# Attention context turned in 32x32 squares on VectorE, output projection one step later, high/middle/low parts made by GpSimd alone

## The chip, the cores and the metric

The kernel runs on one core of one Trainium2 chip. The metric is device time in microseconds of one execution; three executions of the kernel before gave 1026.07, 1026.64 and 1026.84 us, so the median is 1026.64 us.

## The reference, cut to what matters

```python
x = L0_attn_u                                              # 16 sequences, 256 positions, 128 features
x = x + _layernorm(long_convolution(_layernorm(x)))        # by FFT
x = x + _layernorm(_L0_ffn_ref(_layernorm(x), ...))
# _L0_ffn_ref: 6 nodes; node c takes queries, keys and values from earlier nodes
q = ew[c, 0] * (nodes[in_q] @ We[eq] + be[eq])             # k, v likewise, with ew[c, 1], ew[c, 2]
o = _mha(q, k, v, Wq[c], Wk[c], Wv[c], Wo[c])              # 8 heads of 16; softmax(qh kh / 4) vh, then @ wo
nodes[c] = act_w[c] * o + q
```

The scores are large (Wq and Wk carry factors near 200), so the row maximum has to be subtracted before exp, and the scores need nearly fp32 accuracy although they are computed with bf16 matmuls.

## The kernel before

After a stage of about 115 us (`prepare`: the convolution, the first two norms, and the folding of We into Wq, Wk, Wv with their biases) `attend` runs 96 units, one for each node and sequence (`UNITS = NODES * BATCH`). It is a software pipeline written out by hand: step s works on unit s (projections), s-1 (values), s-3 (scores and their row maxima), s-4 (maxima to rows), s-5 (shifted scores, exp, first half of the values product) and s-6 (second half, context, output projection, residual). Every step has eight slots, one for each head; in slot h each engine's stream holds what `pe_step`, `act_step` and `dve_step` list under that h. Each engine works strictly in the order of its stream and waits on semaphores. In each slot TensorE computes the scores of one head into `bank_a` (`pe_scores`, L678) and the shifted transposed scores of another unit's head into `bank_b` (`pe_shifted`, L690); VectorE reduces `bank_a` to row maxima (`dve_max`, L830) and ScalarE exponentiates `bank_b` (`act_exp`, L770). Both banks have two buffers, so TensorE can be at most two heads ahead.

The accuracy comes from parts: q and k are split into three bf16 numbers (hi, mid, lo). The hi part is ScalarE's (`act_hi`, L779 and L781), the rest is VectorE's (`dve_rest`, L841 and L844), mid and lo are GpSimd's (`pool_split`, L889 and L891). SyncE saves the parts to DRAM (L925, L927) and loads them back stacked into 112 partitions (L934). The row maxima are split in the same way by GpSimd (`pool_split_max`, L898 to L904), turned by TensorE (`pe_shift_rows`, L711, called "m"), copied by ScalarE (L788) and sent by a DMA from ScalarE's queue (`send_shift_rows`, L793) into three more rows of the stack, which the shifted scores of the next step read.

The context comes transposed out of the values product (`pe_values`, L702, two halves of four heads into `bank_c`). ScalarE copies it to SBUF (L803), TensorE turns it (job "t1", L723), VectorE takes reciprocals of the sums and multiplies (L858, L862), TensorE turns it back ("t2", L727), ScalarE copies (L808), TensorE applies the output projection ("o", L730) and VectorE adds the residual (L880); all of this is within one step. Projections and turns share three PSUM banks in rotation (`bank_j`; `bank_free` waits until the job three places earlier has been read). The order of jobs is that of the dictionary `JOBS`. After the last unit `last_norms` does the closing norms and stores.

Of the kernel before, what the change touches and what calls it, by code (L numbers as in the profile page):

```python
# [8 lines left out]
ALU = mybir.AluOpType  # L9
# [3 lines left out]
P = 128  # L13
# [10 lines left out]
PAIRS = 7  # L24
STACK = PAIRS * DH
SHIFT = 3
HALF = HEADS // 2
V_LAG, A_LAG, M_LAG, B_LAG, E_LAG = 1, 3, 4, 5, 6
LAST_STEP = UNITS - 1 + E_LAG
# [44 lines left out]
def build(nc, u, k, skip, ew, act_w, We, be, Wq, Wk, Wv, Wo, ln_g, ln_b, dft, out):  # L74
    ctx = ExitStack()
    with ctx:
# [16 lines left out]
        b_v = sb("b_v", [P, NODES, D])  # L93
# [97 lines left out]
def prepare(nc, v):  # L191
# [7 lines left out]
    w_q, w_qh, w_kh, w_v, w_o, b_q, b_k, b_v = (v[n] for n in ("w_q", "w_qh", "w_kh", "w_v", "w_o", "b_q", "b_k", "b_v"))  # L199
# [6 lines left out]
    with ExitStack() as c:  # L206
# [11 lines left out]
        b_rep = sb("b_rep", [P, NODES, P])  # L218
# [25 lines left out]
        wk_turned, be_written, be_ready, bkv_ready, rep_ready = sem("wk_turned"), sem("be_written"), sem("be_ready"), sem("bkv_ready"), sem("rep_ready")  # L244
# [97 lines left out]
        def scale_biases(dve):  # L342
# [10 lines left out]
            dve.wait_ge(bkv_ready, FOLDS)  # L353
            for n in range(NODES):
                nc.vector.tensor_scalar(b_rep[:, n, :], ones[:, :], b_kv[:, 2 * n + 1:2 * n + 2], None, ALU.mult).then_inc(rep_ready, 1)
# [18 lines left out]
        def _(dve):  # L374
# [16 lines left out]
            for r in range(1, ROUNDS - 1):  # L391
# [16 lines left out]
                if r >= 2:  # L408
                    g = r - 2
                    row_variances(n_1, dve, g, tiles(x1g, g), add_y)  # L410
                    row_scales(n_1, dve, g)
            dve.wait_ge(bias_written, 2)
            nc.vector.tensor_copy(b_k[:, :], fold_out[:, 2 * D:2 * D + NODES]).then_inc(bias_ready, 1)
            nc.vector.tensor_copy(b_v[:, 0:4, :], fold_in[:, :].rearrange("p (n d) -> p n d", d=D)).then_inc(bias_ready, 1)
            nc.vector.tensor_copy(b_v[:, 4:6, :], fold_out[:, 0:2 * D].rearrange("p (n d) -> p n d", d=D)).then_inc(bias_ready, 1)
# [64 lines left out]
        def _(pe):  # L480
# [15 lines left out]
            for r in range(ROUNDS):  # L496
# [57 lines left out]
                if r == ROUNDS - 2:  # L554

                    pe.wait_ge(bkv_ready, FOLDS)
                    pe.wait_ge(rep_ready, NODES)
                    for n in range(4):
                        last = nc.tensor.matmul(fold_in[:, n * D:(n + 1) * D], b_rep[:, n, :], w_kv[:, 2 * n + 1, :], start=True, stop=True)
                    last.then_inc(bias_written, 1)  # L560
                    pe.wait_ge(w_drained, FOLDS)
                    for n in range(NODES):
                        nc.tensor.matmul(fold_out[:, 2 * D + n:2 * D + n + 1], w_kv[:, 2 * n, :], b_kv[:, 2 * n:2 * n + 1], start=True, stop=True)
                    for n in range(4, NODES):
                        last = nc.tensor.matmul(fold_out[:, (n - 4) * D:(n - 3) * D], b_rep[:, n, :], w_kv[:, 2 * n + 1, :], start=True, stop=True)
                    last.then_inc(bias_written, 1)


def attend(nc, v):
# [6 lines left out]

    node, ident, ident16 = v["node"], v["ident"], v["ident16"]
    w_q, w_qh, w_kh, w_v, w_o, b_q, b_k, b_v = (v[n] for n in ("w_q", "w_qh", "w_kh", "w_v", "w_o", "b_q", "b_k", "b_v"))
    scratch, ks, values, zeros = v["scratch"], v["ks"], v["values"], v["zeros"]
    with ExitStack() as c:  # L580
# [8 lines left out]
        neg_max = [sb(f"neg_max{i}", [P, HEADS * TILES]) for i in range(2)]  # L589
# [3 lines left out]
        ctx_t = sb("ctx_t", [P, 2, SEQ])  # L593
        recip = sb("recip", [P, TILES * HEADS])
        ctx_n = sb("ctx_n", [P, TILES, HEADS, DH])
        ctx_nt = sb("ctx_nt", [P, SEQ])
        bank_a = [ps(f"bank_a{i}", [P, 512]) for i in range(2)]
# [14 lines left out]
        pv_done, ctx_drained = sem("pv_done"), sem("ctx_drained")  # L612
        hi_ready = {"qh": sem("q_hi_ready"), "k": sem("k_hi_ready")}
        mid_ready = {"qh": sem("q_mid_ready"), "k": sem("k_mid_ready")}
# [4 lines left out]
        recip_ready = sem("recip_ready")  # L619
# [4 lines left out]
        def bank_of(job, u):  # L624
            return bank_j[((u + JOBS[job]) * len(ORDER) + ORDER.index(job)) % 3]

        def bank_free(pe, job, s):

            at = s * len(ORDER) + ORDER.index(job)
            for turn in range(at - 3, -1, -3):  # L630
# [38 lines left out]
        def pe_scores(pe, u, h):  # L669
# [5 lines left out]
            if n >= 2:  # L675
                pe.wait_ge(a_drained, n - 1)
            for t in range(TILES):
                ins = nc.tensor.matmul(bank_a[h % 2][:, t * SEQ:(t + 1) * SEQ], q_[0:STACK, h, t * P:(t + 1) * P],  # L678
                                       k_[0:STACK, h, :], start=True, stop=True)
            ins.then_inc(a_written, 1)  # L680

        def pe_shifted(pe, u, h):
# [6 lines left out]
            for t in range(TILES):  # L689
                ins = nc.tensor.matmul(bank_b[h % 2][:, t * SEQ:(t + 1) * SEQ], k_[:, h, t * P:(t + 1) * P], q_[:, h, :],  # L690
# [3 lines left out]
        def pe_values(pe, u, half):  # L694
            if half == 0 and u >= 1:
                pe.wait_ge(ctx_drained, u)
            pe.wait_ge(drained["v"], u + 1)
            pe.wait_ge(exp_done, HEADS * u + HALF * (half + 1))
            for t in range(TILES):
                for j in range(HALF):  # L700
                    h = HALF * half + j
                    ins = nc.tensor.matmul(bank_c[32 * j:32 * j + 32, half * SEQ:(half + 1) * SEQ],  # L702
                                           values[u % SLOTS][:, t, h, :], probs[:, h, t * SEQ:(t + 1) * SEQ],
# [10 lines left out]
        def pe_context(pe, job, s):  # L714
            u = s - E_LAG
            bank_free(pe, job, s)
            b = bank_of(job, u)
            if job == "t1":
                pe.wait_ge(ctx_drained, u + 1)
                for t in range(TILES):  # L720
                    for half in range(2):
                        n = 2 * t + half
                        ins = nc.tensor.transpose(b[:, n * P:(n + 1) * P], ctx_t[:, half, t * P:(t + 1) * P], ident[:, :])  # L723
            elif job == "t2":
                pe.wait_ge(drained["t1"], u + 1)
                for t in range(TILES):
                    ins = nc.tensor.transpose(b[:, t * P:(t + 1) * P], ctx_n[:, t].rearrange("p h e -> p (h e)"), ident[:, :])  # L727
            else:
                pe.wait_ge(drained["t2"], u + 1)
                ins = nc.tensor.matmul(b[:, 0:SEQ], w_o[:, u // BATCH, :], ctx_nt[:, :], start=True, stop=True)  # L730
            ins.then_inc(written[job], 1)

        def pe_step(pe, s):
            p, w, a, m, b, e = s, s - V_LAG, s - A_LAG, s - M_LAG, s - B_LAG, s - E_LAG
            for h in range(HEADS):
# [9 lines left out]
                if h == 2:  # L745
# [4 lines left out]
                if h == 3 and exists(w):  # L750
                    pe_projection(pe, "v", s)
                if h == 4 and exists(e):
                    pe_context(pe, "t1", s)
                if h == 5 and exists(p):
                    pe_projection(pe, "qh", s)
                if h == 6:
                    if exists(e):
                        pe_context(pe, "t2", s)
                    if exists(b):
                        pe_values(pe, b, 0)  # L760
                if h == 7 and exists(e):
                    pe_context(pe, "o", s)
# [398 lines left out]
```

## Time and profile before

| | |
|---|---|
| median of three executions | 1026.64 us |
| profiled execution, its own time | 1028.5 us |
| its span, first to last instruction | 1026.7 us |
| mean granted TensorE clock | 0.964 of full speed |
| TensorE busy | 939.0 us |
| VectorE busy | 829.0 us |
| ScalarE busy | 711.7 us |
| GpSimd busy | 424.8 us |

The profile is of one execution. "Busy" is the union of an engine's instructions. TensorE's matmuls overlap, so its busy time does not show how much of it is issue and how much latency; the distance between the starts of consecutive matmuls does. Rows of the timeline give start, duration, engine, line and operands, and in brackets how long the engine had been idle and what ended that.

### The profile page before, as it was taken

How to read it: one execution, taken by the hardware profiler on the slowest of the kernel's cores; microseconds unless marked ns; L12 is line 12 of the kernel's file. 1: busy time of each engine (PE TensorE's matmuls, PEld its weight loads, DVE VectorE, ACT ScalarE, POOL GpSimd, SP SyncE). 2: the span in 40 equal slices, each digit the busy share in tenths (PEclk: the TensorE clock that was granted, in tenths of full speed). 3: DMA queues.
4: the chain of work that ended last, by engine and by line, in shares of the span. 5: the costliest groups of instructions: out<-in, count | busy, mean ns of one | idle time of the engine just before them, and what ended most of it. 6: DMA issues, size and time to landing. Idle time of an engine off the chain costs nothing.

```text
span 1026.7 us, 25244 instructions
## 1 busy us (share of the span) xinstructions
PE 939.0 (91%) x8241; PEld 646.2 (63%) x8241; DVE 829.0 (81%) x1963; ACT 711.7 (69%) x1566; POOL 424.8 (41%) x829
## 2 busy tenths in 40 slices
PE   5798579999999999999999999999999999999930
PEld 2344447777777777777777777777777777776520
DVE  6997378888888888888888888888888888888576
ACT  4265447777777777777777777777777777777755
POOL 7360244444444444444444444444444444443145
PEclk9898699999999999999999999999999999999975
DMA  7000398777777777777777777777777777776002
GB/s 210 17 0 1 81 291 223 215 207 216 213 211 212 213 219 216 208 215 214 212 211 212 217 207 215 214 212 212 211 217 217 212 207 209 223 213 191 3 1 82
DMA packets 226062, 186.89 MB, mean 182 GB/s; under 512 B 18298, under 2 KB 204302, under 8 KB 225934
## 3 DMA queue, kind: packets, MB, share of 16 engines
q1 hardware_dynamic: 221038, 184.10, 63.2%
q8 instruction: 68, 1.11, 0.5%
q10 hardware_dynamic: 4896, 1.18, 0.5%
q14 instruction: 60, 0.49, 0.2%
HBM read 93.87 MB, written 90.18 MB: 179 GB/s over the span
## 4 chain that ended last, share of the span: by engine, by line
PE 81%; DVE 3%; ACT 2%; POOL 1%; DMA 1%; issue 1%; SPq 0%; ACTq 0%; POOLq 0%
PE bank_c L702 19%; PE bank_a L678 18%; PE bank_b L690 16%; PE bank_j L655 4%; PE bank_j L723 4%; PE bank_j L657 4%; PE bank_j L665 4%; PE bank_j L660 4%; PE bank_j L730 4%; PE bank_j L727 2%; PE bank_j L711 2%; ACT node L187 1%; DVE neg_max L830 1%; POOL nb_inv L172 1%; DMA qs<-max_rows 0%
## 5 line engine op out<-in xcount | busy, mean ns | idle before, releaser
L830 DVE TENSOR_REDUCE neg_max<-bank_a 128x2 f32<-128x512 f32 x768 | 524.0, 685 | 88.7 <-PE bank_a L678 82.2
L770 ACT ACTIVATE probs<-bank_b 128x512 f32<-128x512 f32 x768 | 457.5, 597 | 170.2 <-PE bank_b L690 169.1
L678 PE MATMUL bank_a<-ks,qs 112*128 112x256 bf16 x1536 | 296.7, 274 | 8.0 <-DMA qs<-parts_scratch 4.2
L690 PE MATMUL bank_b<-qs,ks 115*128 115x256 bf16 x1536 | 293.3, 272 | 2.0 <-DMA qs<-max_rows 1.0
L678 PEld LDWEIGHTS bank_a<-ks,qs 112*128 112x128 bf16 x1536 | 133.2, 98 | 147.0 <-DVE neg_max L830 44.8
L702 PE MATMUL bank_c<-probs,values 128*32 128x256 f32 x3072 | 205.6, 385 | 0.3 <-ACT probs L770 0.3
L889 POOL TENSOR_TENSOR q_parts<-q_rest,zeros 128x256 bf16<-128x256 f32 x96 | 70.0, 729 | 250.2 <-DVE q_rest L844 250.2
L690 PEld LDWEIGHTS bank_b<-qs,ks 115*128 115x128 bf16 x1536 | 148.4, 97 | 25.6 <-ACT probs L770 3.3
L889 POOL TENSOR_TENSOR k_parts<-k_rest,zeros 128x256 bf16<-128x256 f32 x96 | 69.9, 728 | 200.7 <-DVE k_rest L841 200.7
L702 PEld LDWEIGHTS bank_c<-probs,values 128*32 128x32 f32 x3072 | 80.2, 109 | 56.5 <-issue 17.2
L841 DVE SCALAR_TENSOR_TENSOR k_rest<-bank_j,b_k,k_parts 128x256 f32<-128x256 f32 x96 | 46.5, 484 | 58.8 <-ACT k_parts L779 58.8
L803 ACT COPY ctx_t<-bank_c 128x512 f32<-128x512 f32 x96 | 56.3, 587 | 43.6 <-PE bank_c L702 43.6
L891 POOL TENSOR_TENSOR k_parts<-k_rest,k_parts 128x256 bf16<-128x256 f32 x96 | 64.5, 672 | 7.5
L891 POOL TENSOR_TENSOR q_parts<-q_rest,q_parts 128x256 bf16<-128x256 f32 x96 | 64.4, 671 | 7.5
L655 PE MATMUL bank_j<-node,w_q 128*128 128x256 f32 x192 | 59.0, 389 | 2.8 <-DVE q_rest L844 1.9
L723 PE MATMUL bank_j<-ident,ctx_t 128*128 128x128 f32 x384 | 57.7, 272 | 2.7 <-ACT ctx_t L803 2.7
L665 PE MATMUL bank_j<-w_v,node 128*128 128x128 f32 x384 | 59.1, 276 | 0.1
L657 PE MATMUL bank_j<-node,w_kh 128*128 128x256 f32 x192 | 58.6, 387 | 0.0
L660 PE MATMUL bank_j<-node,w_qh 128*128 128x256 f32 x192 | 58.2, 384 | 0.0
L730 PE MATMUL bank_j<-ctx_nt,w_o 128*128 128x256 f32 x192 | 57.3, 380 | 0.6 <-ACT ctx_nt L808 0.6
L813 ACT ACTIVATE node<-bank_j,b_q 128x256 f32<-128x256 f32 x96 | 45.0, 469 | 12.0 <-PE bank_j L655 12.0
L665 PEld LDWEIGHTS bank_j<-w_v,node 128*128 128x128 f32 x384 | 50.8, 192 | 2.3 <-ACT node L813 1.0
(140 smaller groups left out, 1104.7 us busy)
## 6 DMA issues: line engine op xcount, KB each, us to landing
ks<-parts_scratch SPq DMA_DIRECT2D x96, 448.0 KB, 3.8
qs<-parts_scratch SPq DMA_DIRECT2D x96, 448.0 KB, 3.8
parts_scratch<-k_parts SPq DMA_DIRECT2D x192, 192.0 KB, 2.6
parts_scratch<-q_parts SPq DMA_DIRECT2D x192, 192.0 KB, 2.5
parts_scratch<-k_parts SPq DMA_DIRECT2D x96, 64.0 KB, 2.1
parts_scratch<-q_parts SPq DMA_DIRECT2D x96, 64.0 KB, 2.5
x<-in_L_attn_u SPq DMA_DIRECT2D x8, 256.0 KB, 5.8
out<-node SPq DMA_DIRECT2D x8, 256.0 KB, 2.4
```

The lines of the kernel that those rows point to most:

```text
L655: ins = nc.tensor.matmul(b[:, 0:SEQ], w_q[:, n, :], at(q_from, u), start=True, stop=True)
L657: ins = nc.tensor.matmul(b[:, 0:SEQ], w_kh[:, n, :], at(k_from, u), start=True, stop=True)
L660: ins = nc.tensor.matmul(b[:, 0:SEQ], w_qh[:, n, :], at(n, u), start=True, stop=True)
L665: ins = nc.tensor.matmul(b[:, t * D:(t + 1) * D], at(v_from, u)[:, t * P:(t + 1) * P], w_v[:, n, :], start=True, stop=True)
L678: ins = nc.tensor.matmul(bank_a[h % 2][:, t * SEQ:(t + 1) * SEQ], q_[0:STACK, h, t * P:(t + 1) * P], k_[0:STACK, h, :], start=True, stop=True)
L690: ins = nc.tensor.matmul(bank_b[h % 2][:, t * SEQ:(t + 1) * SEQ], k_[:, h, t * P:(t + 1) * P], q_[:, h, :], start=True, stop=True)
L702: ins = nc.tensor.matmul(bank_c[32 * j:32 * j + 32, half * SEQ:(half + 1) * SEQ], values[u % SLOTS][:, t, h, :], probs[:, h, t * SEQ:(t + ...
L723: ins = nc.tensor.transpose(b[:, n * P:(n + 1) * P], ctx_t[:, half, t * P:(t + 1) * P], ident[:, :])
L770: nc.scalar.activation(probs[:, h, :], bank_b[h % 2][:, :], ACT.Exp).then_inc(exp_done, 1)
L830: nc.vector.tensor_reduce(neg_max[u % 2][:, h * TILES:(h + 1) * TILES], bank_a[h % 2][:, :].rearrange("p (t k) -> p t k", t=TILES), axis=A ...
L889: nc.gpsimd.tensor_tensor(mid, rest[job][:, :], zeros[:, :], ALU.add).then_inc(mid_ready[job], 1)
L891: nc.gpsimd.tensor_tensor(lo, rest[job][:, :], mid, ALU.subtract).then_inc(lo_ready[job], 1)
```

## The change

The two turns by TensorE ("t1", "t2") and the two copies by ScalarE go. VectorE turns `bank_c` in squares of 32x32 into a new PSUM bank `ctx_q` (slot 4), takes reciprocals (slot 5), multiplies (slot 6) and turns the result back in squares into `ctx_nt` (slot 7). For the squares to come out in the order of features, the heads are processed in the order `HEAD` = 0, 2, 4, 6, 1, 3, 5, 7. The output projection of a unit moves to slot 2 of the next step, its residual to slot 3 (`N_LAG` = 7), and the whole pipeline has one more step. The new bank is paid for by one bank less for the jobs (`J_BANKS` = 2). "m" and the second half of the values product move from slot 2 to 3, the projection "v" from 3 to 4, the copy of the turned maxima from slot 2 to 3 and their DMA from 3 to 4. ScalarE evicts k and qh in fp32 (`act_evict`) and copies the values (`act_values`, slot 4) in place of VectorE; GpSimd makes all three parts with four operations for each of k and qh in place of two. The bias of the values is no longer added to them but carried through the output projection into one bias for each feature, `b_o`, which the residual adds. The diff, cut:

```diff
-V_LAG, A_LAG, M_LAG, B_LAG, E_LAG = 1, 3, 4, 5, 6
-LAST_STEP = UNITS - 1 + E_LAG
+HEAD = [2 * (i % HALF) + i // HALF for i in range(HEADS)]
+V_LAG, A_LAG, M_LAG, B_LAG, E_LAG, N_LAG = 1, 3, 4, 5, 6, 7
+LAST_STEP = UNITS - 1 + N_LAG
+LAST_OUTPUT = LAST_STEP
+A_BANKS, J_BANKS = 2, 2
...
+                    for n in range(NODES):
+                        for j in range(2):
+                            last = nc.tensor.matmul(fold_in[:, j * NODES + n:j * NODES + n + 1], w_kv[:, 2 * n + j, :],
+                                                    b_kv[:, 2 * n + j:2 * n + j + 1], start=True, stop=True)
                     last.then_inc(bias_written, 1)
+                    pe.wait_ge(bias_ready, 2)
                     pe.wait_ge(w_drained, FOLDS)
                     for n in range(NODES):
+                        last = nc.tensor.matmul(fold_out[:, n:n + 1], w_o[:, n, :], b_v[:, n:n + 1], start=True, stop=True)
...
+        ctx_q = ps("ctx_q", [P, 2, SQUARES, 32])
-        bank_j = [ps(f"bank_j{i}", [P, 512]) for i in range(3)]
-        JOBS = {"q": 0, "k": 0, "m": M_LAG, "v": V_LAG, "t1": E_LAG, "qh": 0, "t2": E_LAG, "o": E_LAG}
+        bank_j = [ps(f"bank_j{i}", [P, 512]) for i in range(J_BANKS)]
+        JOBS = {"q": 0, "k": 0, "o": N_LAG, "m": M_LAG, "v": V_LAG, "qh": 0}
...
             if half == 0 and u >= 1:
-                pe.wait_ge(ctx_drained, u)
+                pe.wait_ge(ctx_turned, u)
...
+        def pe_output(pe, s):
+            u = s - N_LAG
+            bank_free(pe, "o", s)
+            pe.wait_ge(ctx_ready, u + 1)
+            nc.tensor.matmul(bank_of("o", u)[:, 0:SEQ], w_o[:, u // BATCH, :], ctx_nt[:, :], start=True, stop=True).then_inc(written["o"], 1)
...
-                if h == 2:
+                if h == 2 and exists(f):
+                    pe_output(pe, s)
+                if h == 3:
                     if exists(m):
                         pe_shift_rows(pe, s)
                     if exists(e):
                         pe_values(pe, e, 1)
-                if h == 3 and exists(w):
+                if h == 4 and exists(w):
                     pe_projection(pe, "v", s)
...
+        def act_evict(act, job, u):
             act.wait_ge(written[job], u + 1)
+            if u >= 1:
+                act.wait_ge(lo_ready[job], u)
+            src, dst = bank_of(job, u)[:, 0:SEQ], rest[job][:, :]
...
+            ins.then_inc(drained[job], 1)
...
-                if h == 3 and exists(m):
+                if h == 4 and exists(m):
                     send_shift_rows(act, m)
+                if h == 4 and exists(w):
+                    act_values(act, w)
                 if h == 5 and exists(p):
-                    act_hi(act, "qh", p)
+                    act_evict(act, "qh", p)
...
+        def dve_turn(dve, u):
+            dve.wait_ge(pv_done, 2 * u + 2)
+            nc.vector.transpose(ctx_q[:, :, :, :].rearrange("p a n c -> p (a n c)"), bank_c[:, :]).then_inc(ctx_turned, 1)
...
+        def dve_normalize(dve, u):
+            dve.wait_ge(recip_ready, u + 1)
+            nc.vector.tensor_tensor(ctx_n[:, :, :, :].rearrange("p n a e -> p a n e"), ctx_q[:, :, :, 0:DH],
+                                    recip[:, :, :, :].to_broadcast([P, 2, SQUARES, DH]), ALU.mult).then_inc(normed, 1)
+
+        def dve_turn_back(dve, u):
+            dve.wait_ge(normed, u + 1)
             if u >= 1:
+                dve.wait_ge(written["o"], u)
+            nc.vector.transpose(ctx_nt[:, :], ctx_n[:, :, :, :].rearrange("p n a e -> p (n a e)")).then_inc(ctx_ready, 1)
...
+            nc.vector.scalar_tensor_tensor(out=at(n, u), in0=bank_of("o", u)[:, 0:SEQ], scalar=b_o[:, n:n + 1], in1=at(n, u),
+                                           op0=ALU.add, op1=ALU.add).then_inc(drained["o"], 1)
...
         def pool_split(pool, job, u):
             pool.wait_ge(drained[job], u + 1)
             if u >= 2:
                 saved_wait(pool, job, u - 2)
+            full = rest[job][:, :]
+            hi, mid, lo = (parts[job][u % 2][:, i, :] for i in range(3))
+            nc.gpsimd.tensor_tensor(hi, full, zeros[:, :], ALU.add).then_inc(hi_ready[job], 1)
+            pool.wait_ge(hi_ready[job], u + 1)
+            nc.gpsimd.tensor_tensor(full, full, hi, ALU.subtract).then_inc(rest_ready[job], 1)
+            pool.wait_ge(rest_ready[job], u + 1)
+            nc.gpsimd.tensor_tensor(mid, full, zeros[:, :], ALU.add).then_inc(mid_ready[job], 1)
             pool.wait_ge(mid_ready[job], u + 1)
+            nc.gpsimd.tensor_tensor(lo, full, mid, ALU.subtract).then_inc(lo_ready[job], 1)
```

## Rows read from the trace of the kernel before

**Rows 1.** The page: busy time of each engine; the chain that ended last, by engine.
```profile
PE 939.0 (91%) x8241; PEld 646.2 (63%) x8241; DVE 829.0 (81%) x1963; ACT 711.7 (69%) x1566; POOL 424.8 (41%) x829
PE 81%; DVE 3%; ACT 2%; POOL 1%; DMA 1%; issue 1%; SPq 0%; ACTq 0%; POOLq 0%
```

**Rows 2.** Timeline, TensorE, slots 4 to 6 of one step: start, duration, instruction, idle time before.
```profile
507.30 0.60 PE L723 MATMUL bank_j<-ident,ctx_t 128*128 128x128 f32 x4
507.73 0.38 PE L678 MATMUL bank_a<-ks,qs 112*128 112x256 bf16 x2
508.61 0.38 PE L678 MATMUL bank_a<-ks,qs 112*128 112x256 bf16 x2
508.83 0.38 PE L690 MATMUL bank_b<-qs,ks 115*128 115x256 bf16 x2
509.36 1.07 PE L702 MATMUL bank_c<-probs,values 128*32 128x256 f32 x16
```

**Rows 3.** Timeline, TensorE, first matmuls of step 7 and of step 96.
```profile
161.52 0.38 PE L678 MATMUL bank_a<-ks,qs 112*128 112x256 bf16 x2
939.67 0.38 PE L678 MATMUL bank_a<-ks,qs 112*128 112x256 bf16 x2
```

**Rows 4.** Timeline, from "m" to the exp and the DMA behind it; exp and eviction of qh.
```profile
508.37 0.60 ACT L770 ACTIVATE probs<-bank_b 128x512 f32<-128x512 f32 x1 [0.28 <-PE bank_b L690]
508.87 0.38 ACT L781 ACTIVATE q_parts<-bank_j 128x256 bf16<-128x256 f32 x1
...
513.53 0.24 PE L711 MATMUL bank_j<-ident,max_parts 128*48 128x128 bf16 x1
514.70 0.39 PE L678 MATMUL bank_a<-ks,qs 112*128 112x256 bf16 x2
514.93 0.39 PE L690 MATMUL bank_b<-qs,ks 115*128 115x256 bf16 x2
515.35 0.60 ACT L770 ACTIVATE probs<-bank_b 128x512 f32<-128x512 f32 x1
515.36 0.75 ACTq L793 DMA_DIRECT2D qs<-max_rows  x1
```

**Rows 5.** Timeline, GpSimd: first and last operation on the maxima; both on k's parts.
```profile
511.56 0.22 POOL L898 TENSOR_TENSOR max_parts<-neg_max,zeros 128x16 bf16<-128x16 f32 x1 [0.31 <-DVE neg_max L830]
512.46 0.22 POOL L904 TENSOR_TENSOR max_parts<-max_rest,max_parts 128x16 bf16<-128x16 f32 x1
514.33 0.73 POOL L889 TENSOR_TENSOR k_parts<-k_rest,zeros 128x256 bf16<-128x256 f32 x1 [1.64 <-DVE k_rest L841]
515.14 0.67 POOL L891 TENSOR_TENSOR k_parts<-k_rest,k_parts 128x256 bf16<-128x256 f32 x1
```

**Rows 6.** Timeline, VectorE, consecutive instructions of one step.
```profile
508.34 0.42 DVE L862 TENSOR_TENSOR ctx_n<-bank_j,recip 128x256 f32<-128x256 f32 x1
508.68 0.68 DVE L830 TENSOR_REDUCE neg_max<-bank_a 128x2 f32<-128x512 f32 x1
509.28 0.42 DVE L844 TENSOR_TENSOR q_rest<-bank_j,q_parts 128x256 f32<-128x256 f32 x1
```

**Rows 7.** Timeline of the first stage, VectorE beside GpSimd; the like operation among the groups.
```profile
67.66 7.40 POOL L308 TENSOR_TENSOR node<-uf,coef 128x512 f32<-128x512 f32 x6 [8.20 <-ACT uf L432]
68.87 1.36 DVE L359 TENSOR_SCALAR w_q<-w_q,ew_b 128x128 f32<-128x128 f32 x1
...
L339 DVE TENSOR_SCALAR w_qh<-w_q_in 128x128 f32<-128x128 f32 x6 | 1.1, 260 | 0.0
```

**Rows 8.** Timeline, the DMA of the maxima and the next step's first shifted scores, twice.
```profile
140.62 1.34 ACTq L793 DMA_DIRECT2D qs<-max_rows  x1
145.75 0.39 PE L690 MATMUL bank_b<-qs,ks 115*128 115x256 bf16 x2 [0.96 <-DMA qs<-max_rows]
148.69 0.73 ACTq L793 DMA_DIRECT2D qs<-max_rows  x1
152.55 0.38 PE L690 MATMUL bank_b<-qs,ks 115*128 115x256 bf16 x2
```

More of the change, by code:

```diff
@@ L24 @@
 PAIRS = 7
+SQUARES = SEQ // 32
 STACK = PAIRS * DH
@@ L588, in attend @@
         probs = sb("probs", [P, HEADS, TILES * SEQ])
-        neg_max = [sb(f"neg_max{i}", [P, HEADS * TILES]) for i in range(2)]
+        neg_max = [sb(f"neg_max{i}", [P, HEADS, TILES]) for i in range(2)]
         max_rest = sb("max_rest", [P, HEADS * TILES])
@@ L624, in bank_of @@
         def bank_of(job, u):
-            return bank_j[((u + JOBS[job]) * len(ORDER) + ORDER.index(job)) % 3]
+            return bank_j[((u + JOBS[job]) * len(ORDER) + ORDER.index(job)) % J_BANKS]
         def bank_free(pe, job, s):
             at = s * len(ORDER) + ORDER.index(job)
-            for turn in range(at - 3, -1, -3):
+            for turn in range(at - J_BANKS, -1, -J_BANKS):
                 step, other = divmod(turn, len(ORDER))
@@ L674, in pe_scores @@
             n = HEADS * u + h
[L675 to L676 removed]
+            if n >= A_BANKS:
+                pe.wait_ge(a_drained, n - A_BANKS + 1)
+            head = HEAD[h]
             for t in range(TILES):
[L678 to L679 removed]
+                ins = nc.tensor.matmul(bank_a[:, n % A_BANKS, t, :], q_[0:STACK, head, t * P:(t + 1) * P],
+                                       k_[0:STACK, head, :], start=True, stop=True)
             ins.then_inc(a_written, 1)
@@ L712, in pe_shift_rows @@
                                 max_parts[:, :, :].rearrange("p s m -> p (s m)"), ident16[:, :]).then_inc(written["m"], 1)
[L714 to L731, printed above, removed]
+        def pe_output(pe, s):
[3 more added lines that the diff above has]
+            nc.tensor.matmul(bank_of("o", u)[:, 0:SEQ], w_o[:, u // BATCH, :], ctx_nt[:, :], start=True, stop=True).then_inc(written["o"], 1)
         def pe_step(pe, s):
-            p, w, a, m, b, e = s, s - V_LAG, s - A_LAG, s - M_LAG, s - B_LAG, s - E_LAG
+            p, w, a, m, b, e, f = s, s - V_LAG, s - A_LAG, s - M_LAG, s - B_LAG, s - E_LAG, s - N_LAG
             for h in range(HEADS):
@@ L781, in act_hi, with act_values @@
                 ins = nc.scalar.activation(dst, src, ACT.Copy)
-            ins.then_inc(hi_ready[job], 1)
+            ins.then_inc(drained[job], 1)
+        def act_values(act, u):
+            act.wait_ge(written["v"], u + 1)
+            if u >= SLOTS:
+                act.wait_ge(pv_done, 2 * (u - SLOTS) + 2)
+            nc.scalar.copy(values[u % SLOTS][:, :, :, 0:DH], bank_of("v", u)[:, 0:SEQ].rearrange("p (t h e) -> p t h e", t=TILES, h=HEADS)
+                           ).then_inc(drained["v"], 1)
         def act_shift_rows(act, u):
@@ L1120, in act_last @@
     def act_last(act, moment):
[L1121 removed]
+        if moment == (LAST_OUTPUT, 2):
             act_normed(act, 0)
```

162 lines of the change are left out of this document (53 added, 109 removed).

## The prediction

> **What bounds the kernel now.** I read the page first: TensorE is busy 91% of the span, VectorE 81%, GpSimd 41%, and TensorE holds 81% of the chain that ended last [rows 1]. Then the timeline: every step from 7 to 95 is alike, and step 96 begins 778.15 us after step 7, so 89 full steps take 8.743 us each [rows 3]. Inside a step the matmuls start at the distance of their own issue: one slot with a projection is 0.88 us (507.73 to 508.61), a pair of score matmuls 0.22 of it [rows 2]. So TensorE's issue order sets the step, and what the change is worth is worked out for one step and taken 89 times; start and end are added.
>
> **TensorE's own step.** "t1" goes: 0.43 us (507.30 to 507.73). With "t2" the values product starts 0.53 after the last shifted scores (508.83 to 509.36) [rows 2]; without it 0.22 for those scores and about 0.1 of gap stay, so 0.21 goes. The rest only changes slots. 8.743 - 0.43 - 0.21 = 8.10 us if nothing else comes late. The transposes go from ScalarE too (two copies), while it gains one copy of values: it had time before and has more now. I look for what is late next in three loops, each with "m" at time 0.
>
> **GpSimd's loop.** It is new, because one split now has four chained operations. From "m" to the next slot's scores 1.17 us, 0.23 to the shifted scores, 0.42 to their exp: 1.82 [rows 4]. In that slot ScalarE's queue now issues the DMA of the maxima, 0.75 [rows 4], and only then the values copy (0.38, like the eviction), then the exp of slot 5, and 0.50 after its start the eviction of qh with 0.38 [rows 4]: 1.82 + 0.75 + 0.38 + 0.50 + 0.38 = 3.83. GpSimd then needs 0.73 for hi, a rest operation between 0.67 and 0.73 (say 0.70), 0.73 for mid, 0.67 for lo, and between them 0.08, the gap between 514.33 + 0.73 and 515.14 [rows 5]: 3.07, and 0.08 to begin. The split of the next maxima follows in its stream: 511.56 to 512.68, 1.12 [rows 5], and about 0.1 to TensorE. 3.83 + 0.08 + 3.07 + 1.12 + 0.10 = 8.20 us, and then "m" of the next step can go. If ScalarE's queue is not held by the DMA issue, the exp of slot 5 starts 0.42 after its own scores, at 1.17 + 0.88 + 0.23 + 0.42 = 2.70, the chain to qh is 3.58 and the loop 7.95, below TensorE's 8.10. The row says that the queue is at it for 0.75 us, not that the engine waits. I take 8.17, nearer to the row; both ends stay in the range. k's split lies inside this loop, in the time GpSimd waits for qh, and costs nothing there; were it late too, each 0.1 would be 0.1 of the step.
>
> **VectorE's loop.** It loses both rest operations and the two additions to values and gains two turns. No trace row shows a turn. The nearest: a reduction of 512 elements out of PSUM takes 0.68, and an operation on 256 elements 0.42 [rows 6]. From below, a turn could cost what the streaming share of these does (0.26 more for 256 more, so about 0.52 and 0.26); from above twice the streaming, 1.21 and 0.69. I take 0.70 and 0.40, the rows' own. In a row of VectorE instructions each starts about 0.08 before the former one's recorded end (0.60 from 508.68 to 509.28, 0.34 from 508.34 to 508.68 [rows 6]). From the scores of slot 4: 0.42 to the reduction, then reduction 0.60, turn 0.62, reduction 0.60, reciprocal 0.25, reduction 0.60, product 0.34, reduction 0.60, turn back 0.32, the next step's first reduction 0.68, hop 0.06, and with that TensorE may do slot 2 (0.88) and slot 3 (0.53 to "m" and 1.17 behind it): 7.67 us. So VectorE is 0.5 us short of setting the step; the two turns together may be that much dearer. The Trainium skill's page "VectorE: DVE Perf Modes", section "The three transpose paths", gives 311 ns for 128x128 bf16; with that page's clock of 0.96 GHz for the further elements I estimate 0.71 and 0.44, by which this loop would be 7.72 and the sum the same; no run so far shows it.
>
> **What else changes place.** The output projection in slot 2 needs the turn back, ended more than 1 us before. With two banks in rotation every job waits for the one two places earlier: q for the values copy, k for qh, o for q, "m" for k, v for the residual, qh for "m"'s copy; each reader is due 0.4 us or more before, so I cost it at nothing. Were v to wait for the residual (behind the reduction of slot 3 on VectorE), slots 4 and 5 and GpSimd's chain would move by the same amount. SyncE's saves start some 1.5 us later for each of k and qh, since their lo part does; a stack has more than two steps until the scores read it.
>
> **Start and end.** In the first steps there are only projections, and two more operations for each of k and qh make the first stacked unit come 2 x 1.55 = 3.1 us later (0.73 + 0.08 + 0.70 - and hops - twice [rows 5]); with the first loop at GpSimd's pace I say +3.7, bounds 2 and 5. The bias chain before it: +0.2, since VectorE waits for 12 narrow matmuls that are done early. The end has one step more, but steps 99 to 101 lose their copies and turns on the path: -0.5. Together +3.4.
>
> **Sum.** 89 x (8.17 - 8.743) + 3.4 = -47.6 us on the span of 1026.7 us; the profiled execution itself took 1028.5, so it would be 980.9, and the median of the runs before is 1.9 below that: 1026.6 - 47.6 = 979.0 us. With loops from 8.00 to 8.25 and the start from 2 to 5, its own range is 962 to 987.
>
> **The rivals.**
>
> *A dear turn.* If fp32 streams through the squares at half rate, VectorE's loop is 7.67 + 0.53 + 0.27 = 8.47, the bound, and the time 1026.6 - 24.3 + 3.4 = 1006 us. The same end is reached another way: the turn back is the first VectorE instruction of the step with its only tensor in SBUF and its output there, and GpSimd will be at work most of the step. Beside GpSimd's products such an operation took 1.36 us where it takes 0.26 alone [rows 7]. With 0.9 us more the loop is 8.57 and the time 1015. For it: nothing in the step before had that form beside a long GpSimd operation. Against: the reductions run beside GpSimd now and keep their 0.68. The Trainium skill's page "SBUF — State Buffer", section "Who interferes with whom", has a VectorE instruction with one SBUF input contend with GpSimd only in a two-port mode and names copy, cast and tensor_scalar for these; if the turn is not one of them, by that rule the forecast stands, and the row of the tensor_scalar agrees with it.
>
> *GpSimd stretched.* If its operations are 20% longer beside a fuller VectorE and with fp32 outputs, its loop gains 0.2 x (3.07 + 1.12) = 0.84, is 9.04, and the time 1056; at 12% it equals 8.70 and the time 1026. For it: no row shows four such operations in a chain. Against: fp32 and bf16 outputs of the maxima's operations take the same 0.22 here [rows 5].
>
> *The maxima's rows land late* (the slower end). "m" now stands one slot later, and its DMA is issued at 1.82 after it; the next step's first shifted scores stand 2.84 before the next "m". So the step cannot be shorter than 1.82 + 2.84 plus the landing time. Before it was covered: 148.69 to 152.55 is 3.86 us without a wait [rows 8], which allows 8.52 here at worst. But the first of these DMAs held TensorE until 5.1 us after its issue [rows 8]. From a landing of 4.05 on the kernel is slower; at 5.1 the step is 9.76 and the time 1026.6 + 90.5 + 3.4 = 1120 us. Only that one row speaks for it.
>
> *No gain.* The steps stay at 8.74, because the wait for "m" takes the place of the turns: 1030 us. It is the middle of GpSimd's rival and counted there.
>
> **How the numbers follow.** Forecast 0.64, dear turn 0.18, GpSimd stretched 0.08, late rows 0.08, 0.02 for others. The measurement tells 0.2% (2 us) from no change. Faster: 0.64 + 0.18 + a little of GpSimd's = 0.84; same 0.03; slower 0.13. Likeliest 979 us. The range takes the forecast's own and the dear turn up to 1012, where about 0.2 is left out: 960 to 1012.
>
> **What would show it.** In the trace after: first matmuls of steps 8.1 to 8.25 us apart; no L723 or L727 kind of matmul; VectorE's two turns near 0.70 and 0.40 us; TensorE idle only in front of "m", released by GpSimd's split, with 0.05 to 0.1 us each step; GpSimd busy about 6.5 of 8.2 us. The prediction is wrong if TensorE waits in front of the shifted scores of slot 0 for the DMA, or in front of the scores for VectorE's reductions, or if a GpSimd operation takes more than 0.8 us.

## The result and the profile after

The changed kernel takes **978.59 us** (median of 4 runs, 976.89 to 983.03), the kernel before 1026.74 beside it (4 runs, 1026.07 to 1028.42): a ratio of 0.9535, interval 0.9501 to 0.957. The profiled execution is the longest of the four: 983.03 us, span 981.2. Everything below is taken from that one and set against its span.

The page of after, busy time of each engine, and its chain by engine (against [rows 1]):
```profile
PE 882.8 (90%) x7677; PEld 583.0 (59%) x7677; DVE 788.8 (80%) x1765; ACT 642.0 (65%) x1470; POOL 685.8 (70%) x1213
PE 75%; DMA 3%; DVE 3%; POOL 3%; ACT 2%; issue 1%; SPq 0%; ACTq 0%; POOLq 0%; DVEq 0%
```
TensorE lost 56 us of work and is still busy 90%. GpSimd rose from 41% to 70%. A DMA now holds 3% of the chain.

Timeline of after: the first matmuls of step 7 and step 96, and the last batch of `na_stats`, the statistics that the closing norms begin with (columns: start, duration, instruction, idle time before; answers to [rows 3]):
```profile
163.32 0.38 PE L687 MATMUL bank_a<-ks,qs 112*128 112x256 bf16 x2
...
889.28 0.38 PE L687 MATMUL bank_a<-ks,qs 112*128 112x256 bf16 x2
...
950.55 1.67 DVE L147 BATCH_NORM_STATS2 na_stats<-bank_a 128x6 f32<-128x128 f32 x8
```
The same batch in the timeline of before:
```profile
996.10 1.66 DVE L141 BATCH_NORM_STATS2 na_stats<-bank_a 128x6 f32<-128x128 f32 x8
```
These four rows and [rows 3] divide the whole gain. The 89 steps take 725.96 us where they took 778.15: **-52.2**, or 8.157 each. Step 7 begins 1.8 later: **+1.8**. From step 96 to that batch it is 61.27 us against 56.43: **+4.8**; behind it both kernels need 30.6. The sum is -45.6, and the spans differ by 45.5.

One step of after in the timeline, by instructions, from "m" (L720) to the next "m" (answers to [rows 4], [rows 5], [rows 6]):
```profile
508.38 0.22 PE L720 MATMUL bank_j<-ident,max_parts 128*48 128x128 bf16 x1
...
510.18 0.60 ACT L761 ACTIVATE probs<-bank_b 128x512 f32<-128x512 f32 x1 [1.01 <-PE bank_b L699]
510.19 0.76 ACTq L790 DMA_DIRECT2D qs<-max_rows  x1
...
510.57 0.72 DVE L825 STREAM_TRANSPOSE ctx_q<-bank_c 128x512 f32<-128x512 f32 x1
...
511.04 0.37 ACT L778 COPY values<-bank_j 128x256 f32<-128x256 f32 x1 [0.27 <-issue]
511.20 0.65 DVE L820 TENSOR_REDUCE neg_max<-bank_a 128x2 f32<-128x512 f32 x1
...
511.31 0.60 ACT L761 ACTIVATE probs<-bank_b 128x512 f32<-128x512 f32 x1
511.80 0.39 ACT L771 ACTIVATE q_rest<-bank_j 128x256 f32<-128x256 f32 x1
512.27 0.73 POOL L874 TENSOR_TENSOR q_parts<-q_rest,zeros 128x256 bf16<-128x256 f32 x1 [1.04 <-ACT q_rest L771]
...
513.51 0.38 PE L699 MATMUL bank_b<-qs,ks 115*128 115x256 bf16 x2
513.82 0.73 POOL L878 TENSOR_TENSOR q_parts<-q_rest,zeros 128x256 bf16<-128x256 f32 x1
513.87 0.43 DVE L840 STREAM_TRANSPOSE ctx_nt<-ctx_n 128x256 f32<-128x256 f32 x1
514.23 1.92 DVE L820 TENSOR_REDUCE neg_max<-bank_a 128x2 f32<-128x512 f32 x3
...
515.26 0.22 POOL L887 TENSOR_TENSOR max_parts<-neg_max,zeros 128x16 bf16<-128x16 f32 x1
516.16 0.22 POOL L893 TENSOR_TENSOR max_parts<-max_rest,max_parts 128x16 bf16<-128x16 f32 x1
516.52 0.22 PE L720 MATMUL bank_j<-ident,max_parts 128*48 128x128 bf16 x1
```
Read downwards, this is GpSimd's loop of the prediction: 3.89 us from "m" to the start of hi (512.27), 2.99 to the split of the maxima (515.26), 1.12 for that split, 0.14 to "m". Together 8.14. The turn takes 0.72 and the next instruction starts 0.63 behind it; the turn back takes 0.43 (0.36), with a GpSimd operation of 0.73 beside it that keeps its length.

And what only some steps show: the waits of TensorE's weight loads in after (waited for: us in total, times, longest), then the timeline of after around the longest of them:
```profile
PEld bank_b L699 <- DMA qs<-max_rows: 9.4, 14, 2.4
```
```profile
894.29 0.73 ACTq L790 DMA_DIRECT2D qs<-max_rows  x1
...
896.96 0.38 PE L687 MATMUL bank_a<-ks,qs 112*128 112x256 bf16 x2
899.51 0.60 PE L699 MATMUL bank_b<-qs,ks 115*128 115x256 bf16 x2 [2.17 <-DMA qs<-max_rows]
899.91 0.63 PE L687 MATMUL bank_a<-ks,qs 112*128 112x256 bf16 x2
```
The rows of the maxima have from 510.19 to 513.51, 3.32 us, before the shifted scores of slot 0 want them. At 894.29 they needed 5.2. [Rows 8] showed both lengths already: 3.86 without a wait, and 5.1.

### The profile page after: what moved, and what is told of

The parts are those of the page before. It is cut to its first block, busy times and chain, and to the rows that moved or that the text cites. A ratio compares the mean times of both kernels' runs of the same rounds, so it can differ in the third digit from the quotient of the medians.

```text
span 981.2 us, 23637 instructions
## 1 busy us (share of the span) xinstructions
PE 882.8 (90%) x7677; PEld 583.0 (59%) x7677; DVE 788.8 (80%) x1765; ACT 642.0 (65%) x1470; POOL 685.8 (70%) x1213
## 3 DMA queue, kind: packets, MB, share of 16 engines
q10 hardware_dynamic: 4896, 1.18, 0.6%
## 4 chain that ended last, share of the span: by engine, by line
PE 75%; DMA 3%; DVE 3%; POOL 3%; ACT 2%; issue 1%; SPq 0%; ACTq 0%; POOLq 0%; DVEq 0%
PE bank_c L711 19%; PE bank_a L687 18%; PE bank_b L699 17%; PE bank_j L727 4%; PE bank_j L665 4%; PE bank_j L663 4%; PE bank_j L673 4%; PE bank_j L668 4%; DMA qs<-max_rows 3%; PE bank_j L720 2%; ACT node L193 1%; DVE na_stats L147 1%; POOL nb_inv L178 1%; ACT probs L761 0%; DVE nb_stats L147 0%
## 5 line engine op out<-in xcount | busy, mean ns | idle before, releaser
L820 DVE TENSOR_REDUCE neg_max<-bank_a 128x2 f32<-128x512 f32 x768 | 506.7, 672 | 148.9 <-PE bank_a L687 148.6
L761 ACT ACTIVATE probs<-bank_b 128x512 f32<-128x512 f32 x768 | 452.2, 601 | 209.0 <-PE bank_b L699 207.7
L687 PEld LDWEIGHTS bank_a<-ks,qs 112*128 112x128 bf16 x1536 | 134.0, 98 | 147.8 <-DVE neg_max L820 42.4
L874 POOL TENSOR_TENSOR q_parts<-q_rest,zeros 128x256 bf16<-128x256 f32 x96 | 70.1, 730 | 95.3 <-ACT q_rest L771 95.3
L874 POOL TENSOR_TENSOR k_parts<-k_rest,zeros 128x256 bf16<-128x256 f32 x96 | 70.0, 729 | 44.2 <-ACT k_rest L769 44.2
L878 POOL TENSOR_TENSOR q_parts<-q_rest,zeros 128x256 bf16<-128x256 f32 x96 | 69.8, 727 | 7.5
L878 POOL TENSOR_TENSOR k_parts<-k_rest,zeros 128x256 bf16<-128x256 f32 x96 | 69.8, 727 | 7.5
L825 DVE STREAM_TRANSPOSE ctx_q<-bank_c 128x512 f32<-128x512 f32 x96 | 69.3, 722 | 1.7 <-PE bank_c L711 1.7
L876 POOL TENSOR_TENSOR k_rest<-k_rest,k_parts 128x256 f32<-128x256 f32 x96 | 64.7, 673 | 7.5
L876 POOL TENSOR_TENSOR q_rest<-q_rest,q_parts 128x256 f32<-128x256 f32 x96 | 64.4, 671 | 7.5
```

Source lines behind the costliest of these rows:

```text
L687: ins = nc.tensor.matmul(bank_a[:, n % A_BANKS, t, :], q_[0:STACK, head, t * P:(t + 1) * P], k_[0:STACK, head, :], start=True, stop=True)
L761: nc.scalar.activation(probs[:, h, :], bank_b[h % 2][:, :], ACT.Exp).then_inc(exp_done, 1)
L820: nc.vector.tensor_reduce(neg_max[u % 2][:, HEAD[h], :], bank_a[:, n % A_BANKS], axis=AX.X, op=ALU.max, negate=True).then_inc(a_drained, 1)
L874: nc.gpsimd.tensor_tensor(hi, full, zeros[:, :], ALU.add).then_inc(hi_ready[job], 1)
L876: nc.gpsimd.tensor_tensor(full, full, hi, ALU.subtract).then_inc(rest_ready[job], 1)
L878: nc.gpsimd.tensor_tensor(mid, full, zeros[:, :], ALU.add).then_inc(mid_ready[job], 1)
```

## The experiments

The theory: three things lie close together in one step. TensorE's own issue needs about 8.06 us, GpSimd's loop about 8.11, and the maxima's rows have 3.3 us to land, which is too little now and then. The rival readings: VectorE or the turns set the step; or the late rows are chance and nothing to mend. "Step" is the distance of first score matmuls, mean over steps 7 to 96; a time from a single run is told apart only by many microseconds, so those runs are read by their steps.

**The changed kernel again.** No edit.

> The changed kernel itself once more, on the chip of the runs below. Theory T (two loops nearly tied: TensorE's issue at 8.06 us a step, GpSimd's loop from one split to the next at 8.11; the DMA of the maxima's rows late in some steps): the median step is 8.11 us again, and the mean is 0.02 to 0.06 above it, with a number of late steps that differs from run to run. 975 to 983 us. Rival: the late steps belong to one chip or one run; then they are gone here and mean and median agree.

Measured: 981.4 us (979.96 to 982.57), ratio 0.9549 (0.9533 to 0.9566), step 8.173, median 8.114. Its weight loads waited for the rows 23 times, 12.5 us in all, not 14 times and 9.4. The step without a late landing repeats; how many rows are late does not. The longest landing stands in step 97 in both executions (5.2 us in after, 4.8 here); why there stays open.

**The rows sent a slot earlier.**
```
-                if h == 4 and exists(m):
                     send_shift_rows(act, m)
```
(the call now stands behind the copy of the rows in slot 3)

> The DMA of the maxima's rows is issued in slot 3, straight behind their copy, in place of slot 4 behind the next exp: about 1.1 us earlier. Theory T: no step waits for it any more (0 in place of 14 late steps among the full ones), and since ScalarE's queue is free in slot 4, the values copy, the exp and qh's eviction come about 0.2 earlier, GpSimd's loop falls to 7.9 and TensorE's own 8.06 remains: mean step 8.06 in place of 8.16, 966 to 972 us. Rival A (late rows are a matter of DMA traffic, not of the moment of issue): as many late steps as before, 975 us or more. Rival B (TensorE's issue alone sets the step at 8.11): no late steps, but the step stays at 8.11: about 974.

Measured: 974.11 us (973.31 to 974.97), ratio 0.9482 (0.9465 to 0.9498); step 8.085, mean and median, and no step more than 0.1 us above it. Its weight loads waited for the rows twice, 0.5 us in all. Timeline of this run:
```profile
498.73 0.73 ACTq L790 DMA_DIRECT2D qs<-max_rows  x1
...
503.00 0.38 PE L699 MATMUL bank_b<-qs,ks 115*128 115x256 bf16 x2
...
507.76 0.60 ACT L761 ACTIVATE probs<-bank_b 128x512 f32<-128x512 f32 x1 [0.97 <-PE bank_b L699]
508.25 0.37 ACT L778 COPY values<-bank_j 128x256 f32<-128x256 f32 x1
```
The rows have 4.27 us now instead of 3.32. The issue no longer stands between the exp and the values copy either, which starts 0.49 behind the exp instead of 0.86, so GpSimd's loop got shorter as well; yet the step stops at 8.085. That earlier rows hold TensorE less is shown; that they never come late is not, as the last run below has late ones again with the same edit. The time is 2 us above the expected range, since the step left is 8.085 and not 8.06.

**More work on TensorE.** Four transposes of the identity into bank_c's free half in slot 7, 0.44 us of issue:
```
+                if h == 7 and exists(b):
+                    for t in range(4):
+                        nc.tensor.transpose(bank_c[:, SEQ + (t % 2) * P:SEQ + (t % 2 + 1) * P], ident[:, :], ident[:, :])
```


> Four transposes of 128 columns (the identity into the half of the context's bank that is free then), as many as the turn that the change removed, added in slot 7, which lies outside GpSimd's loop. Theory T: TensorE's issue is 8.06 + 0.43 = 8.49 us a step, 89 x 0.38 = 34 us more than the changed kernel. Rival (GpSimd's loop alone sets the step, TensorE has slack of its own): 8.11 to 8.2 us a step, less than 8 us more.

Measured: 1012.73 us, step 8.520, that is 8.085 + 0.435. TensorE's issue is a bound at 8.085.

**More work on GpSimd.** One more operation ahead of qh's split, into a tile that nothing reads:
```
...
+            if job == "qh":
+                nc.gpsimd.tensor_tensor(spare[:, :], full, zeros[:, :], ALU.add)
```


> One more operation of GpSimd (128x256, fp32 to bf16, into a tile that nobody reads) in front of the split of qh. Theory T: GpSimd's loop is 8.11 + 0.70 = 8.8 us a step, TensorE waits 0.7 in front of the turn of the maxima in every step, about 60 us more than the changed kernel. Rival (TensorE's issue sets the step and GpSimd has slack): the step stays within 0.1 of 8.11, less than 10 us more.

Measured: 1038.3 us, step 8.786 in the median. The timeline of this run shows "m" held by the split:
```profile
505.94 0.73 POOL L876 TENSOR_TENSOR spare<-q_rest,zeros 128x256 bf16<-128x256 f32 x1 [1.02 <-ACT q_rest L772]
506.63 0.72 POOL L877 TENSOR_TENSOR q_parts<-q_rest,zeros 128x256 bf16<-128x256 f32 x1
...
510.50 0.22 POOL L896 TENSOR_TENSOR max_parts<-max_rest,max_parts 128x16 bf16<-128x16 f32 x1
510.87 0.22 PE L721 MATMUL bank_j<-ident,max_parts 128*48 128x128 bf16 x1 [0.65 <-POOL max_parts L896]
```
The new operation costs 0.69 from start to start, and 8.786 - 0.69 = 8.10: GpSimd's loop is a bound too, 0.01 to 0.03 above TensorE's. In after "m" starts 0.36 behind the start of the split's last operation, as it does here (0.37), with a step of 8.11 there.

**The turn done twice**, the first time into a tile that nothing reads:
```
...
+            nc.vector.transpose(spare[:, :], bank_c[:, :]).then_inc(spare_turned, 1)
             nc.vector.transpose(ctx_q[:, :, :, :].rearrange("p a n c -> p (a n c)"), bank_c[:, :]).then_inc(ctx_turned, 1)
```


> VectorE turns the context's bank a second time, into an SBUF tile that nobody reads, right in front of the turn that counts: 0.63 us more in VectorE's loop. By the prediction's sum the loop is 7.67 + 0.63 = 8.30 us and sets the step: 17 us more than the changed kernel. By the slack that the trace after shows (0.44 idle in front of the reduction of slot 7 and 0.14 behind the first one) it is 8.16: the step grows by 0.05, 4 us. Rival (VectorE is the bound already): the step grows by 0.63, 56 us.

Measured: 989.05 us, median step 8.192, so 0.08 more than in after for 0.63 us of VectorE; neither the prediction's sum (8.30) nor the slack read off the trace (8.16) gave that. Waits of this run:
```profile
PEld bank_c L713 <- DVE ctx_q L829: 31.7, 95, 0.9
```
The values product of slot 6 waits for the turned bank, a place that no sum had as a loop. About 0.5 us of slack lies there.

**Both bounds shortened.** q's matmul replaced by two bf16 matmuls of the identity, and GpSimd's rest operation left out for k and qh (the output is not the reference's):
```
-                ins = nc.tensor.matmul(b[:, 0:SEQ], w_q[:, n, :], at(q_from, u), start=True, stop=True)
+                for t in range(TILES):
+                    ins = nc.tensor.matmul(b[:, t * P:(t + 1) * P], ident16[:, :], ident16[:, :], start=True, stop=True)
...
-            nc.gpsimd.tensor_tensor(full, full, hi, ALU.subtract).then_inc(rest_ready[job], 1)
```


> Two things left out of the changed kernel: the query projection's fp32 matmul is replaced by two bf16 matmuls of the identity (about 0.32 us less of TensorE's issue, in slot 0, outside GpSimd's loop), and GpSimd's rest operation is dropped for k and qh (0.75 us less in its loop), so the queries and parts are not the reference's. Theory T: TensorE's issue is 8.085 - 0.32 = 7.77 and GpSimd's loop 7.36; what is left is TensorE or VectorE's loop, 7.7 to 7.8 us a step, 30 us less than the changed kernel. Rival (VectorE's loop of the prediction, or ScalarE, lies just below the two): 8.0 or more.

Measured: 962.37 us, median step 8.000; the expectation missed by 0.2, and the rival's 8.0 is what came. The timeline of this run shows who holds the step:
```profile
505.30 0.39 PE L688 MATMUL bank_a<-ks,qs 112*128 112x256 bf16 x2
...
511.20 0.39 PE L688 MATMUL bank_a<-ks,qs 112*128 112x256 bf16 x2
...
511.63 0.69 DVE L821 TENSOR_REDUCE neg_max<-bank_a 128x2 f32<-128x512 f32 x1 [0.38 <-PE bank_a L688]
512.23 0.43 DVE L841 STREAM_TRANSPOSE ctx_nt<-ctx_n 128x256 f32<-128x256 f32 x1
512.59 1.85 DVE L821 TENSOR_REDUCE neg_max<-bank_a 128x2 f32<-128x512 f32 x3
...
513.30 0.11 PEld L688 LDWEIGHTS bank_a<-ks,qs 112*128 112x128 bf16 x2 [0.28 <-DVE neg_max L821]
```
A **mixed loop**: TensorE from the scores of slot 2 to those of slot 7 (505.30 to 511.20, 5.90), then VectorE's reduction of slot 7, turn back and first reduction of the next step (to 513.19), and 0.11 until slot 2's scores have their bank: 8.00. Two runs were made for it.

**The turn back done twice** (into a tile that nothing reads first):
```
...
+            nc.vector.transpose(spare[:, :], ctx_n[:, :, :, :].rearrange("p n a e -> p (n a e)")).then_inc(spare_turned, 1)
             nc.vector.transpose(ctx_nt[:, :], ctx_n[:, :, :, :].rearrange("p n a e -> p (n a e)")).then_inc(ctx_ready, 1)
```


> The changed kernel with the turn back done twice, the first time into a tile that nothing reads (one more VectorE operation of 0.43 us, 0.36 from start to start, in slot 7). Theory (a mixed loop stands just below TensorE's step: TensorE from slot 2's scores to slot 7's, then VectorE's reduction of slot 7, turn back and first reduction of the next step, 8.00 us as the run with both loops shortened showed): it becomes 8.36, the step is 8.33 to 8.40 and the time about 22 us above the changed kernel's, 1001 to 1006 us; TensorE waits in front of slot 2's scores for VectorE's reduction. Rival (the prediction's own VectorE loop of 7.67, with 0.5 us of slack): 7.67 + 0.36 = 8.03, the step stays at 8.11 and the time at 978 to 983 us.

Measured: 998.1 us, step 8.333, where the mixed loop said 8.36 and VectorE's loop of the prediction no change. Timeline of this run:
```profile
508.38 0.11 PEld L689 LDWEIGHTS bank_a<-ks,qs 112*128 112x128 bf16 x2 [0.47 <-DVE neg_max L822]
```
The wait stands in front of slot 2's scores, each step. One operation of 0.36 us raised the step by 0.22: the slack was about 0.1. (The time is 3 us under its expected range, which was counted on the median step: the mean rose from 8.157 by 0.176, 15.7 us on 89 steps, and 983.0 + 15.7 is 998.7.)

**The turn back moved, with both bounds shortened**: behind the first reduction of the next step.
```
                     dve_max(dve, a, h)
+                if h == 0 and exists(f):
+                    dve_turn_back(dve, f)
...
-                if h == 7 and exists(e):
-                    dve_turn_back(dve, e)
```


> The kernel with both loops shortened (q's matmul replaced by two bf16 matmuls of the identity, GpSimd's rest operation dropped for k and qh), and the turn back moved behind the first reduction of the next step; the output projection still has it in time. Theory (the mixed loop holds that kernel's step of 8.00): the loop loses the 0.36 of the turn back, so it is 7.64, the next bound is TensorE's own issue at about 7.8 or the second reduction, about 0.1 late: step 7.65 to 7.85, time 13 to 30 us below that kernel's 962, 932 to 950 us. Rival (something else holds that step, GpSimd's chain or ScalarE's queue): the step stays within 0.05 of 8.00 and the time within 958 to 966 us.

Measured: 961.09 us, median step 7.947. By its numbers the rival holds, and the theory's size missed. The timeline of this run says why it moved only 0.05:
```profile
509.38 0.39 PE L688 MATMUL bank_a<-ks,qs 112*128 112x256 bf16 x2
...
509.81 1.29 DVE L821 TENSOR_REDUCE neg_max<-bank_a 128x2 f32<-128x512 f32 x2 [0.38 <-PE bank_a L688]
509.83 0.38 PE L688 MATMUL bank_a<-ks,qs 112*128 112x256 bf16 x2
...
510.55 0.11 PEld L688 LDWEIGHTS bank_a<-ks,qs 112*128 112x128 bf16 x2 [0.18 <-DVE neg_max L821]
510.56 0.39 PE L688 MATMUL bank_a<-ks,qs 112*128 112x256 bf16 x2
511.44 0.38 PE L688 MATMUL bank_a<-ks,qs 112*128 112x256 bf16 x2
```
Slot 2 starts 0.88 behind slot 1 (510.56 to 511.44) and no longer waits, so the mixed loop through it is gone. But slot 0 takes 0.73 us (509.83 to 510.56) where it had 0.88: the edit saved 0.14 there and not the 0.3 that I had counted, and 8.085 - 0.14 = 7.945 is what was measured. The rows say what holds it there: the reduction of slot 7 starts at 509.81 and takes 0.69, and the weights of slot 1, which wait for it, load at 510.55, 0.05 behind its end. That is a second mixed loop (TensorE from slot 1 to slot 7, the reduction of slot 7, slot 1 again), of 7.95 us. In after the scores of slot 1 start 0.2 behind that reduction, and slot 0 takes 0.87 as in before, so they are not held. The cause that the rival named, GpSimd's chain or ScalarE's queue, isn't in the rows: the longest waits of this run's weight loads are for VectorE's reductions, and none is for the split.

**VectorE keeps its rest operations**, ScalarE makes hi, GpSimd only mid and lo:
```
+                ins = nc.vector.tensor_tensor(dst, src, hi, ALU.subtract)
...
-            nc.gpsimd.tensor_tensor(hi, full, zeros[:, :], ALU.add).then_inc(hi_ready[job], 1)
...
-            nc.gpsimd.tensor_tensor(full, full, hi, ALU.subtract).then_inc(rest_ready[job], 1)
```


> One part undone: ScalarE writes the hi parts again, VectorE subtracts them (behind the reductions of slots 1 and 5), GpSimd makes mid and lo only; all else is as in the changed kernel. GpSimd's loop falls by 1.1 us below TensorE's issue. Theory T: VectorE's instruction in slot 5 has to wait for ScalarE's eviction of qh and pushes the product, the turn back and the next step's first reduction, so VectorE's loop is the bound with 8.3 to 8.4 us: 15 to 25 us more than the changed kernel. Rival (the parts on GpSimd brought nothing, the gain is the transposes' alone): 8.085 us a step, as fast as the changed kernel or a few us faster.

Measured: 995.17 us, step 8.318. Waits of this run:
```profile
PEld bank_a L687 <- DVE neg_max L820: 81.2, 271, 1.3
DVE q_rest L833 <- ACT q_parts L771: 38.5, 96, 1.7
```
As the theory said, VectorE, waiting for ScalarE in the middle of its row of reductions, would have been the bound; the move of the parts to GpSimd is worth 0.2 us a step here.

**The rows sent earlier, and the closing norms a step earlier.**
```
-LAST_OUTPUT = LAST_STEP
+LAST_OUTPUT = LAST_STEP - 1
```


> The early DMA of the maxima's rows as in send_early, and besides the closing norms' first moments one step earlier (their first turn at the start of step 100 in place of 101, the second in step 101). Theory T: the full steps are as in send_early (8.085 us, no late ones); the end was 2 us longer after the change because the closing norms began one step later, and gets 2 to 4 us shorter: 970 to 972 us, ratio to the kernel before 0.944 to 0.947. Rival (the end is set by the last residual, not by the first turn): no difference from send_early, ratio 0.948.

Measured: 971.99 us (970.58 to 973.74) against 1028.46 for the kernel before in the same runs, ratio 0.9439 (0.9419 to 0.9459). Step 96 begins at 882.65 and the batch of statistics at 939.52, 56.87 us later; with the rows sent earlier alone it is 58.18 (882.75 to 940.93), in after 61.27. First scores of step 98 in the timelines of before, after, the rows sent earlier, and this run:
```profile
955.55 0.38 PE L678 MATMUL bank_a<-ks,qs 112*128 112x256 bf16 x2
907.57 0.38 PE L687 MATMUL bank_a<-ks,qs 112*128 112x256 bf16 x2
897.82 0.38 PE L687 MATMUL bank_a<-ks,qs 112*128 112x256 bf16 x2
898.76 0.38 PE L687 MATMUL bank_a<-ks,qs 112*128 112x256 bf16 x2
```
From step 98 to the batch that is 40.55, 42.98, 43.11 and 40.76 us: the closing norms' place is worth about 2.4, and it comes back with the edit, as the theory said. From step 96 to step 98 it is 15.88, 18.29, 15.07 and 16.11, as this run has late rows again:
```profile
PEld bank_b L699 <- DMA qs<-max_rows: 3.8, 7, 1.7
```
The longest is in step 97 once more: issued at 886.60, the rows were waited for until 892.04, 5.4 us, where the edit gives them 4.27. This is the fastest kernel of the study whose output is the reference's.

## Why the prediction came out near, and where its steps missed

979.0 was forecast and 978.59 measured; the forecast mechanism, TensorE's issue and GpSimd's loop nearly tied, is the one that happened, with late rows added. Against the profiled execution (983.03, where the sum said 980.9), the steps came out 1.2 us and the start 2.1 us better than said and the end 5.3 us worse, so the misses partly cancel. By its steps:

- **TensorE's own step, 8.10: right.** 8.085 with the rows sent earlier, and 0.435 of added issue came through whole. In all 0.66 us went (8.743 - 8.085), where the rows of before gave 0.64 for "t1" and "t2".
- **GpSimd's loop, 8.17 taken, 8.11 measured: right in its order, a little high in the sum.** 3.89 for the predicted 3.91 to hi, 2.99 for 3.07 through hi, rest, mid and lo, 1.12 for 1.12, 0.14 for 0.10. The disputed link is settled: the DMA issue does hold ScalarE (an idle time of 0.27 in front of the values copy, which starts 0.86 behind the exp, and 0.49 where the issue stands elsewhere). Two links missed and cancel: 0.86 for the 0.75 counted as the issue, and the exp of slot 5 starts 0.27 behind that copy and not 0.38.
- **VectorE's loop, 7.67 and "0.5 us short of setting the step": wrong.** The turns cost what was said (0.63 and 0.36 from start to start, for 0.62 and 0.32). What failed is the choice of the loop: the sum ran from slot 4's scores through an unbroken row on VectorE, while the tight one goes along TensorE to slot 7 and only then to VectorE, for three instructions. It is 8.00, so the slack is 0.1. Two more were missed: the loop of 7.95 through slot 1, and the values product of slot 6 behind the turn (slack 0.5). None was binding, and that alone kept the time right: a turn back 0.36 dearer cost 0.22 a step, where the sum said nothing.
- **The dear turn and the contention: not so.** The turns take 722 and 435 ns on average; the estimate of 0.71 and 0.44 from the page "VectorE: DVE Perf Modes" of the Trainium skill (section "The three transpose paths") agrees with these rows. The turn back takes 0.43 beside a GpSimd operation and 0.44 to 0.45 in the three units where none runs, and GpSimd's 0.73 beside it is as long as elsewhere, as the Trainium skill's page "SBUF — State Buffer", section "Who interferes with whom", would have it if the turn is none of the instructions it names. GpSimd is not stretched either: its four operations average 0.73, 0.67, 0.73 and 0.67 us.
- **The maxima's rows late: a rival that happened in part.** Its condition was stated rightly: 1.81 from "m" to the issue (1.82 was said) and 3.01 from the first shifted scores to the next "m" (2.84 was said) leave 3.32 us in an 8.14 us step, less than the 3.86 that [rows 8] had without a wait. The chance of 0.08 was put on all landings being slow; what came is a spread, in which 14 landings of the whole run held TensorE. The mean step of 8.157 over a median of 8.113 is 3.9 us in 89 steps, and about 3.2 more stand behind step 96 (18.29 - 15.07). It should have been a term of the sum and not an all-or-nothing case.
- **The start, +3.9 (3.7 and the bias chain's 0.2), measured +1.8: too high.** From the first projection (113.86, before 115.13) to step 7 it is 49.46 us against 46.39, +3.1, where +3.7 was said. What stands ahead of the first projection is 1.3 shorter and not 0.2 longer, but that is within the spread: in the nine runs that change nothing ahead of it, after among them, the first projection starts between 113.07 and 115.92 us. So no run shows the bias chain's 0.2, and the 2.1 that the start came out better is in part chance.
- **The end, -0.5: wrong sign, +4.8.** Up to step 98 it is +2.4: about 3.2 for the late rows of step 97, less 0.8, as the steps there are shorter. Behind step 98 it is +2.4 again, for the closing norms that wait for the step added at the end; started a step earlier they give it back (40.76 us, and 40.55 in before). The prediction counted copies saved on the path and not what one more stage of delay does to work that is scheduled by step number.
- **The signs named against it: one came.** TensorE did wait for the DMA in front of slot 0's shifted scores, 14 times. Its weight loads wait for VectorE's reductions too (42.4 us, 101 times), but they did in before (44.8, 107 times), and slots 0 to 2 take 0.87 us each as a slot with a projection did there (0.88); so those waits cost nothing. No operation of GpSimd's splits took more than 0.74.

These misses (-1.2, -2.1, +5.3) sum to +2.0 us; the profiled execution was 2.1 above the sum made for it, 983.0 for 980.9. That the median was hit within 0.4 us is partly luck.

## What to carry to other kernels

When two engines trade work inside one step, write down each loop that leads from an engine through others and back to a buffer it needs, not one loop an engine; the tight one here changed engines after slot 7, and its slack was a fifth of what the sum of one engine's row gave. A DMA that something waits for is a term with a spread: compare the room it has with the longest landing in the trace of before, and buy room by issuing it earlier, which here gave 4 to 7 us more and left the longest landing late. Delaying a stage by a step is paid at the end of the loop: look there for work that is started by a step's number.

## What was not expected of the hardware

The landing of the maxima's rows (1.18 MB in 96 transfers) varies between executions of the same kernel: 14 waits for it in one run and 23 in the other. The price can be more than the wait. In after, TensorE's granted clock by stretches of the timeline (columns: us; busy of PE, PEld, DVE, ACT, POOL; PEclk; DMA share; GB/s):
```profile
505.00:515.00 10.00, 10.00 (x92) 7.00 (x91) 8.63 (x17) 7.28 (x17) 8.10 (x15) 1.00 0.83 229
...
899.50:902.50 3.00, 2.99 (x13) 2.03 (x14) 1.38 (x2) 1.79 (x3) 0.00 (x0) 0.50 0.00 0
```
Behind the 2.17 us of idle TensorE worked at 0.50, the lower of its two levels (1.2 GHz), for 3 us, and the pairs of matmuls took 0.63 us instead of 0.38. In the repeat the wait at the same place left TensorE idle for 1.75 us, and over the next 3 us the clock stayed at 1.00: from step 96 to step 98 that run took 16.53 us and after 18.29, 1.8 more for 0.4 more of idle time.
